# Edge layers of a graph network: order of Abs, clamp, sum and product, Exp in two halves, four message buffers

## The diff under test

ScalarE takes the absolute value straight after the gather, no longer after the clamp; it then exponentiates the half that Abs wrote, and the other half once the clamp is there. VectorE's clamp waits for Abs. VectorE's step for a group becomes: clamp of this group, remainder and destination one-hot of the group before, lane one-hots two groups ahead, sum, product. The message parts and the destination one-hots get four buffers (one for each group of a block) where they had two.

```diff
-        ohd = carve(2 * MT * P, bf16).rearrange("p (u t d) -> p u t d", u=2, t=MT)
-        ew = carve(2 * 6 * MT * C, f32).rearrange("p (u k e) -> p u k e", u=2, k=6)
+        ohd = carve(GA * MT * P, bf16).rearrange("p (j t d) -> p j t d", j=GA, t=MT)
+        ew = carve(2 * 3 * MT * C, f32).rearrange("p (u k e) -> p u k e", u=2, k=3)
+        msg = carve(GA * 3 * MT * C, f32).rearrange("p (j k e) -> p j k e", j=GA, k=3)
...
                     act.wait_ge(s_ga, a * GA + (w * NG + j + 3))
                     act.wait_ge(s_m, f)
+                    a_.activation(logs(u, n, 1).rearrange("p (t c) -> p t c", t=n), pre(u, n)[:, :, C:H], ACT.Abs).then_inc(s_abs, 1)
+                    act.wait_ge(s_abs, f)
+                    a_.activation(logs(u, n, 1), logs(u, n, 1), ACT.Exp, scale=-1.0).then_inc(s_ea, 1)
                     act.wait_ge(s_cap, f)
-                    a_.activation(logs(u, n, 1).rearrange("p (t c) -> p t c", t=n), pre(u, n)[:, :, C:H], ACT.Abs).then_inc(s_ea, 1)
-                    act.wait_ge(s_ea, a * (2 * GA) + (w * NG * 2 + 2 * j + 1))
-                    a_.activation(logs(u, n), logs(u, n), ACT.Exp, scale=-1.0).then_inc(s_ea, 1)
+                    a_.activation(logs(u, n, 0), logs(u, n, 0), ACT.Exp, scale=-1.0).then_inc(s_ea, 1)
...
-                def bounded(a, j):
+                def step(a, j, ua, ahead):
 
                     u, n = j % 2, tiles(j)[1]
-                    dve.wait_ge(s_ga, a * GA + (w * NG + j + 3))
+                    f = a * GA + (w * NG + j + 1)
+                    first = isinstance(a, int) and a * GA + j == 0
+                    dve.wait_ge(s_abs, f)
                     v.tensor_scalar(logs(u, n, 0).rearrange("p (t c) -> p t c", t=n), pre(u, n)[:, :, 0:C], -CAP, None, ALU.max).then_inc(s_cap, 1)
...
+                    if not first:
+                        leave_message(a - 1 if j == 0 else a, (j - 1) % GA)
+                    if j == GA - 1 and not (isinstance(a, int) and a == 0):
+                        add_sums(a - 1, 1 - ua)
                     if ahead is not None:
                         lanes_onehot(ahead, (j + 2) % GA)
...
+                    dve.wait_ge(s_act, f)
                     v.scalar_tensor_tensor(logs(u, n, 1).rearrange("p (t c) -> p t c", t=n), pre(u, n)[:, :, C:H], 0.0,
                                            logs(u, n, 1).rearrange("p (t c) -> p t c", t=n), ALU.max, ALU.add).then_inc(s_prf, 1)
...
+                    dve.wait_ge(s_sgm, f)
+                    if w or not (isinstance(a, int) and a == 0):
+                        dve.wait_ge(s_scf, a * GA + (w * NG + j - 1))
+                    dve.wait_ge(s_prf, f + 2)
+                    v.tensor_tensor(part(j, n, 0), logs(u, n, 1), gate(u, n), ALU.mult).then_inc(s_m, 1)
+
+                def leave_message(a, j):
+
+                    n = tiles(j)[1]
+                    dve.wait_ge(s_m, a * GA + (w * NG + j + 3))
+                    v.tensor_tensor(part(j, n, 1), part(j, n, 0), top(part(j, n, 0)), ALU.subtract).then_inc(s_r, 1)
+                    dve.wait_ge(s_scf, a * GA + (w * NG + j - 1)) if w or not (isinstance(a, int) and a == 0) else None
+                    v.tensor_tensor(ohd[:, j, 0:n, :].rearrange("p t (d j) -> p t d j", j=2), over2(iota_h[:, 0:P], n),
+                                    dlp[:, bass.ds(a * TB + tiles(j)[0], n), :].unsqueeze(2).broadcast_to([P, n, C, 2]), ALU.is_equal).then_inc(s_oh2, 1)
+                for j in range(GA):
+                    step(0, j, 0, (j + 2) // GA)
+                with dve.Fori(0, (B - 3) // 2) as p:
+                    for f in range(GA, 3 * GA):
+                        step(p * 2 + f // GA, f % GA, f // GA % 2, p * 2 + (f + 2) // GA)
+                for f in range((B - 2) * GA, B * GA):
+                    step(f // GA, f % GA, f // GA % 2, (f + 2) // GA if f + 2 < B * GA else None)
+                leave_message(B - 1, GA - 1)
```

More of the change, by code:

```diff
@@ L772, in gnn_kernel @@
         s_red = sem("s_red")
-        s_ae = sem("s_ae")
         s_lxd = sem("s_lxd")
@@ L817, in gnn_kernel @@
         s_ea = sem("s_ea")
+        s_abs = sem("s_abs")
         s_c2 = sem("s_c2")
@@ L883, in gate, with part, message @@
             return ew[:, u, 2, 0:n * C]
-        def part(u, n, k):
-            return ew[:, u, 3 + k, 0:n * C]
+        def part(j, n, k):
+            return msg[:, j, k, 0:n * C]
         def top(v):
             return v.bitcast(bf16)[:, 1::2]
-        def message(u, t):
-            return ew[:, u, 3:6, t * C:(t + 1) * C].bitcast(bf16)[:, :, 1::2]
+        def message(j, t):
+            return msg[:, j, :, t * C:(t + 1) * C].bitcast(bf16)[:, :, 1::2]
         def group_rows(j):
@@ L988, in rest @@
                     pool.wait_ge(s_r, a * GA + (w * NG + j + 1))
-                    g.tensor_tensor(part(j % 2, n, 2), part(j % 2, n, 1), top(part(j % 2, n, 1)), ALU.subtract).then_inc(s_r2, 1)
+                    g.tensor_tensor(part(j, n, 2), part(j, n, 1), top(part(j, n, 1)), ALU.subtract).then_inc(s_r2, 1)
                 for j in range(GA):
@@ L1322, in scatter @@
                     for t in range(n):
-                        last = t_.matmul(ps[:, 6 + ua, 0:3 * C], ohd[:, u, t, :], message(u, t), start=j == 0 and t == 0, stop=j == GA - 1 and t == n - 1)
+                        last = t_.matmul(ps[:, 6 + ua, 0:3 * C], ohd[:, j, t, :], message(j, t), start=j == 0 and t == 0, stop=j == GA - 1 and t == n - 1)
                     last.then_inc(s_scf, 1)
@@ L1656, in add_sums @@
                     v.tensor_tensor(row, row, sumc[:, 0, :], ALU.add).then_inc(s_accf, 1)
-                def bounded(a, j):
-                    u, n = j % 2, tiles(j)[1]
-                    dve.wait_ge(s_ga, a * GA + (w * NG + j + 3))
[L1662 to L1676, removed]
@@ L1678, in step @@
                 def step(a, j, ua, ahead):
                     u, n = j % 2, tiles(j)[1]
+                    f = a * GA + (w * NG + j + 1)
+                    first = isinstance(a, int) and a * GA + j == 0
+                    dve.wait_ge(s_abs, f)
+                    v.tensor_scalar(logs(u, n, 0).rearrange("p (t c) -> p t c", t=n), pre(u, n)[:, :, 0:C], -CAP, None, ALU.max).then_inc(s_cap, 1)
+                    if not first:
+                        leave_message(a - 1 if j == 0 else a, (j - 1) % GA)
@@ L1681, in step @@
+                    if j == GA - 1 and not (isinstance(a, int) and a == 0):
+                        add_sums(a - 1, 1 - ua)
                     if ahead is not None:
                         lanes_onehot(ahead, (j + 2) % GA)
-                    if not (isinstance(a, int) and a * GA + j == 0):
-                        closing(a - 1 if j == 0 else a, (j - 1) % GA)
-                    dve.wait_ge(s_act, a * GA + (w * NG + j + 1))
+                    dve.wait_ge(s_act, f)
                     v.scalar_tensor_tensor(logs(u, n, 1).rearrange("p (t c) -> p t c", t=n), pre(u, n)[:, :, C:H], 0.0,
@@ L1687, in step @@
                                            logs(u, n, 1).rearrange("p (t c) -> p t c", t=n), ALU.max, ALU.add).then_inc(s_prf, 1)
[L1688 to L1701, removed]
@@ L1702, in _ @@
-                for j in (GA - 2, GA - 1):
-                    step(B - 1, j, (B - 1) % 2, None)
-                closing(B - 1, GA - 1)
+                    dve.wait_ge(s_sgm, f)
[10 more added lines that the diff above has]
+                                    dlp[:, bass.ds(a * TB + tiles(j)[0], n), :].unsqueeze(2).broadcast_to([P, n, C, 2]), ALU.is_equal).then_inc(s_oh2, 1)
```

## The program it belongs to

```python
def _cgconv(x, edge_index, Wf, bf, Ws, bs):
    j, i = (edge_index[0], edge_index[1])
    z = jnp.concatenate([x[i], x[j]], axis=-1)
    m = jax.nn.sigmoid(z @ Wf + bf) * jax.nn.softplus(z @ Ws + bs)
    agg = jax.ops.segment_sum(m, i, num_segments=x.shape[0])
    return x + agg
h = jax.nn.relu(_cgconv(x, edge_index, Wf1, bf1, Ws1, bs1))
return jax.nn.relu(_cgconv(h, edge_index, Wf2, bf2, Ws2, bs2))
```

## Baseline

| | |
|---|---|
| time, median of 3 | 1943.37 us (1943.14 to 1948.66) |
| profiled execution | 1947.13 us, its span 1945.3 us |
| PE busy in the span | 1587.7 us (82%) |
| DVE busy | 1622.4 us (83%) |
| ACT busy | 964.0 us (50%) |
| POOL busy | 339.0 us (17%) |

### One profiled run, no edit

One profiled execution on the slowest core, in us unless ns is written; L12 is line 12 of the kernel. 1 busy time (PEld: TensorE's weight loads), 2 busy tenths in 40 slices (PEclk: granted clock), 3 DMA queues, 4 the chain that ended last, 5 costly groups with the idle time before them and its releaser, 6 DMA issues.

```text
span 1945.3 us, 60150 instructions
## 1 busy us (share of the span) xinstructions
PE 1587.7 (82%) x24760; PEld 1488.4 (77%) x24763; DVE 1622.4 (83%) x2238; ACT 964.0 (50%) x1166; POOL 339.0 (17%) x209
## 2 busy tenths in 40 slices
PE   3346766467769889899999999999899999999995
PEld 2335655356669889888898998989788998989895
DVE  8889999799963443557999999999679999999996
ACT  0100000155531101026777777777567777777774
POOL 0000000000000000002333333333213333333332
PEclk9988778789989889879999999999899999999997
DMA  2000000000000000013434443443134334443441
GB/s 67 0 1 2 0 0 0 19 0 0 0 1 1 2 1 1 2 36 135 148 136 149 147 149 136 144 150 141 52 121 151 140 139 149 147 143 140 150 147 48
DMA packets 37941, 150.44 MB, mean 77 GB/s; under 512 B 10863, under 2 KB 11703, under 8 KB 37869
## 3 DMA queue, kind: packets, MB, share of 16 engines
q1 hardware_dynamic: 37869, 149.39, 21.7%
HBM read 146.48 MB, written 2.89 MB: 77 GB/s over the span
## 4 chain that ended last, share of the span: by engine, by line
issue 45%; PE 21%; DVE 18%; POOL 12%; ACT 2%; DVEq 1%; POOLq 0%; DMA 0%; ACTq 0%
POOL arena L989 12%; PE ps L1195 11%; DVE l L1423 4%; PE ps L1176 2%; DVE arena L664 2%; DVE arena L668 2%; PE ps L1289 2%; DVE arena L656 1%; DVE arena L598 1%; PE ps L1260 1%; PE ps L427 1%; DVE arena L590 1%; PE ps L1212 1%; PE ps L1179 1%; PE ps L1308 0%
## 5 line engine op out<-in xcount | busy, mean ns | idle before, releaser
L1308 PE MATMUL ps<-arena 128*128 128x128 bf16 x7500 | 729.1, 219 | 62.4 <-DVE arena L1686 62.4
L1311 PE MATMUL ps<-arena 128*128 (+1 forms) x5700 | 630.6, 219 | 0.0
L989 POOL TENSOR_TENSOR arena<-arena 128x576 f32<-128x576 f32 x200 | 336.4, 1682 | 1575.9 <-DVE arena L1674 1575.9
L1308 PEld LDWEIGHTS ps<-arena 128*128 128x128 bf16 x7500 | 493.4, 98 | 97.8 <-DVE arena L1686 61.2
L1311 PEld LDWEIGHTS ps<-arena 128*128 128x128 bf16 x5700 | 400.8, 98 | 1.3
L1119 ACT ACTIVATE arena<-arena 128x1152 f32<-128x1152 f32 x200 | 244.1, 1220 | 6.3
L1117 ACT ACTIVATE arena<-arena 128x1152 f32<-128x1152 f32 x200 | 244.0, 1220 | 6.4
L1115 ACT ACTIVATE arena<-ps 128x576 f32<-128x576 f32 x200 | 136.0, 680 | 222.2 <-DVE arena L1662 222.2
L1195 PE MATMUL ps<-gs,arena 128*128 128x192 bf16 x2500 | 223.8, 252 | 25.7 <-DVEq L1511 25.7
L1195 PEld LDWEIGHTS ps<-gs,arena 128*128 128x128 f16 x2500 | 215.7, 101 | 28.9 <-DVEq L1510 26.4
L1323 PE MATMUL ps<-arena 128*128 128x192 bf16 x1900 | 206.1, 254 | 13.0 <-POOL arena L989 13.0
(11 more groups left out here) (217 smaller groups left out, 1432.7 us busy)
## 6 DMA issues: line engine op xcount, KB each, us to landing
arena<-lane_rows SPq DMA_DIRECT2D x150, 672.0 KB, 3.9
arena<-lane_rows SPq DMA_DIRECT2D x50, 800.0 KB, 4.1
xh<-in_x SPq DMA_DIRECT2D x1, 781.2 KB
out_x<-xh SPq DMA_DIRECT2D x1, 781.2 KB
lane_rows<-gs SPq DMA_DIRECT2D x1, 550.0 KB
slots<-tab SPq DMA_DIRECT2D x1, 475.0 KB, 2.9
slots<-tab SPq DMA_DIRECT2D x1, 391.0 KB, 3.6
arena<-in_dst SPq DMA_DIRECT2D x1, 390.6 KB
```

The lines of the kernel that those rows point to most:

```text
L989: g.tensor_tensor(part(j % 2, n, 2), part(j % 2, n, 1), top(part(j % 2, n, 1)), ALU.subtract).then_inc(s_r2, 1)
L1308: t_.matmul(o, w_, PQ[:, b, 1, k, :], start=i == 0 and k == 0, stop=False)
L1311: last = t_.matmul(o, osT[:, u, ne + t, :], r, start=False, stop=k == 2)
```

## Expected

With VectorE (92.96 of 100 us) and TensorE (94.00) almost full in the edge layers, only waiting was left to win: 1943 us less VectorE's Ln wait, 50 x 0.86 = 43 us, predicted as 1901 us, range 1889 to 1920.

## Timing with the edit

Slower: a run takes 5.4% more time than it did.

The changed kernel took 2051.44 us (median of 4 runs, 2046.84 to 2052.3); beside it the kernel before took 1945.74 (1943.14 to 1948.66). The ratio is 1.0538, 95% interval 1.0513 to 1.0563: 5.4% slower, where 2.2% faster was forecast. The profiled execution's span is 2050.5 us, 105.2 over the 1945.3 of before.

A forecast was written before the change was run, and what follows sets the result against it.

The forecast's parts named there:

- change the order of VectorE's work, not its amount: Edge layers, VectorE: moving the product behind the sum and four buffers leave six passes per group, before and after.
- VectorE's wait for the Ln: Edge layers, ahead of the sum: VectorE's 0.86 us wait per block goes, 50 x 0.86 = 43 us.
- a margin of 0.1: Between ScalarE's Ln and VectorE's sum: the Ln should just be there, 0.1 us ahead.
- forecast some 2.8: ScalarE's path between Abs and the sum: clamp, half an Exp and Ln, some 2.8 us.
- its three terms: ScalarE's path to the sum: clamp about 0.79, half an Exp 0.71, Ln 1.22 us.
- forecast some 2.9: VectorE between Abs and sum: clamp, remainder, destination and lane one-hot, 0.79+0.79+0.79+0.95 less overlap, some 2.9 us.
- the forecast sum of 1901 us: Whole kernel: 1943 us less the 43 us of VectorE's wait, predicted as 1901 us.
- The clamp was to run under the first half Exp: Edge layers: with Abs ahead, ScalarE starts at the gather's end and VectorE's clamp runs under the first half Exp.
- the 0.2 us per group of the forecast: ScalarE: splitting Exp adds about 0.2 us per group, which has room at 77.09 of 100 us busy.
- The way to the other side that the prediction named: Ln margin missed, VectorE stops about 0.3 us in each of 200 groups: 1960 us; chance of slower 0.06.
- TensorE did not limit the changed kernel: Edge layers: TensorE, stopping 12.2 us in 200 us for the sum, could give back 61 us, so doesn't limit.

## Looking back

### Why the prediction was wrong

**The main cause.** The new order of VectorE's step puts the lane one-hot (the pass that builds the gather's one-hots for two groups ahead) right behind two passes on the message of the group before: the remainder, which subtracts a bf16 part from the product, and the destination one-hot. In one group of four it puts the add of the block sums there. The end of the remainder starts GpSimd's subtract, so the lane one-hot (or the add) begins while it runs, and VectorE's instruction then stands still until GpSimd is done. The lane one-hot went from 947 to 1657 ns, 141.9 us over 200 groups; the add from 225 to 660 ns, 21.7 us over 50 blocks. VectorE's busy time rose by 151.1 us, less than the 163.6 of the two together, mostly because the records of neighbouring passes overlap by some 11 us more. With the lane one-hot moved ahead of the remainder and all else of the change kept, the kernel took 1934.84 us where the change took 2051.44. With GpSimd's subtract cut to 64 columns (the rest of that message part left out) and VectorE's order left as the change has it, it took 1899.73 (one run). And the kernel before, with nothing but its lane one-hot moved behind the remainder, rose from 1947.9 to 2078.52 (one run).

That the pass stands still, and does not merely run slower, shows in where it ends. In the changed kernel 148 lane one-hots began under a subtract that had 1.08 to 1.31 us to go, and all ended at a fixed distance after it: 0.71 to 0.73 us for 128x2688, 0.84 to 0.86 for 128x3200, against lengths of 0.91 and 1.04 us when nothing is in the way. With the subtract cut to 64 columns 148 of them began with 0.22 to 0.24 us to go and ended at the same distances. So all but about 0.2 us of the pass comes after the subtract's end (an estimate, 0.91 - 0.72 and 1.04 - 0.85).

**The step that failed** is that the new places of VectorE's passes "change the order of VectorE's work, not its amount: six passes per group before and after". The number of passes did stay, 2238 instructions; their lengths did not. The prediction carried each pass's length from the old order into the new one, without asking what GpSimd does under it, so its sum put at nothing what came to 141.9 and 21.7 us. That the old order avoids the collision could be read in the timeline before (start us, us, engine, instruction; other rows left out):

```profile
1200.86 0.75 DVE L1675 TENSOR_TENSOR arena<-iota_h,arena 128x1152 bf16<-128x1152 bf16 x1
...
1201.02 1.59 POOL L989 TENSOR_TENSOR arena<-arena 128x576 f32<-128x576 f32 x1 [3.63 <-DVE arena L1674]
...
1201.53 0.75 DVE L1686 SCALAR_TENSOR_TENSOR arena<-ps,arena 128x576 f32<-128x576 f32 x1
...
1202.19 0.88 DVE L1662 TENSOR_SCALAR arena<-ps 128x704 f32<-128x704 f32 x1
...
1202.99 0.91 DVE L1627 TENSOR_SCALAR arena<-arena,iota_p 128x2688 bf16<-128x2688 bf16 x1
```

Under GpSimd's subtract (1201.02 to 1202.61) VectorE began only the sum and the clamp, which read the gather's PSUM buffer and keep their lengths there (0.75 us, and 0.88 for 11 tiles). The lane one-hot, which reads and writes SBUF alone, began 0.38 us after the subtract's end. The old order kept the two apart; the new one puts them on top of each other. The Trainium skill, "SBUF — State Buffer", section "Who interferes with whom", says that `tensor_scalar` can enter modes that take the port pair VectorE shares with GpSimd, that a `tensor_tensor` with two SBUF inputs competes with GpSimd's reads too, that the one that issues second waits for the whole of the other, and that one SBUF input outside those modes does not compete. The traces agree: the SBUF-to-SBUF lane one-hot grew from 1.04 to 1.94 us in one step, the 64-column add from 225 to 660 ns, and sum and clamp under the subtract did not grow. In which mode the lane one-hot ran, no run shows.

**What held.** VectorE's wait for the Ln was to give back 43 us. The idle time ahead of the sum fell from 50.5 to 3.5 us over the run, and VectorE's idle time in all by 45.9. In the changed kernel the longer lane one-hot could have hidden a late Ln anyway; but with GpSimd's subtract cut to 64 columns, and the lane one-hot short again, it was 4.4 us, so the new order does remove that wait. There the Ln ended 0.34 us ahead of the sum in the median step, where the forecast left a margin of 0.1: in groups of 9 tiles the time from the clamp's start to the Ln's end was mostly 2.67 us (forecast some 2.8, though its three terms add up to 2.72), and to the sum's start mostly 2.87 to 3.14 (forecast some 2.9). That kernel took 1899.73 us, and its span was 47.4 us shorter than before (1897.9 against 1945.3), of which 45.2 are VectorE's idle time: the forecast sum of 1901 us describes the change without the collision, and only that. That the two times lie so close is in part chance: the forecast takes 42 us off 1943, while this one run lies 48.2 under the 1947.9 of the kernel before beside it.

**What came otherwise on ScalarE.** The clamp was to run under the first half Exp. In none of the 200 steps, of the changed kernel or of the one with the cut subtract, did it end before that half Exp did, and ScalarE's wait for the clamp moved from Abs to the other half: 222.2 us over the run before, 271.0 in the changed kernel, 117.4 with the cut subtract. This hardly delayed the sum, as the margin above shows. Splitting Exp cost ScalarE 23.9 us (964.0 to 987.9 busy), less than the 0.2 us per group of the forecast, and it had the room.

**The way to the other side that the prediction named** was not what happened. It feared that the Ln would come late and VectorE stop about 0.3 us in every group. In 200 us of the changed kernel VectorE did not stop ahead of the sum at all (0.0 us), nor with the subtract cut (0.0 us). The time came in as longer instructions, and no view of waits shows it; the mean length of a group, set beside the one before, does.

**TensorE** did not limit the changed kernel, as forecast. Its idle time ahead of the gathers grew from 62.4 to 158.6 us, as the sum that frees its buffer came later; that follows from VectorE's longer step. With the subtract cut to 64 columns it was busy 97.16 of 100 us, about as full as VectorE with 97.19.

### What to carry to other kernels

When a change reorders VectorE's passes, lay the new order over GpSimd's passes in the timeline, and find each pass with its data in SBUF alone that would start under one. Price it by what GpSimd has left plus nearly all of its own length: here a lane one-hot of 1.04 us took 1.94 when the subtract had 1.09 to go. Of the passes tried here, those that read PSUM (sum, clamp, reduce) kept their lengths under the subtract, so they can stand behind the instruction that releases GpSimd, and lane one-hot and block sums ahead of it: that placement is the difference between 2051.44 and 1916.09 us for the same change. An engine's busy time that rises at the same number of instructions can be a wait that the profile counts as work, as VectorE's was here (1622.4 to 1773.5 us).

### What the runs showed of the hardware that was not expected

GpSimd's own span seems to hold such a wait as well. In the changed kernel with GpSimd's subtract cut to 64 columns, that pass took, in GpSimd's timeline:

```profile
1206.83 0.74 POOL L990 TENSOR_TENSOR arena<-arena 128x64 f32<-128x64 f32 x1 [3.91 <-DVE arena L1686]
1212.16 0.87 POOL L990 TENSOR_TENSOR arena<-arena 128x64 f32<-128x64 f32 x1 [4.60 <-DVE arena L1686]
```

and the destination one-hots of VectorE that had begun ahead of them, in the timeline of VectorE:

```profile
1206.66 0.75 DVE L1688 TENSOR_TENSOR arena<-iota_h,arena 128x1152 bf16<-128x1152 bf16 x1
...
1212.00 0.89 DVE L1688 TENSOR_TENSOR arena<-iota_h,arena 128x1408 bf16<-128x1408 bf16 x1
```

The same 64 columns take 0.74 us behind a 9-tile one-hot and 0.87 behind one of 11 tiles, and end 0.16 and 0.14 us after it (1207.57 against 1207.41, 1213.03 against 1212.89). So GpSimd seems to wait for the one-hot that began first. By that some 0.6 us of the full subtract's 1.6 would be waiting too, an estimate from one step of the changed kernel with its subtract whole (the subtract begins at 1206.97, the destination one-hot ends at 1207.56); no run took the one-hot away. How the loss would go with another form of lane one-hot was not tried either.
